# A graph kernel's first layer: merging the sorted edge rows four by four instead of two by two

## The edit

Rows are merged four by four: the four rows of a lane are two from either end, so that a lane has 8192 edges and a tile of 128 spans about half as many nodes. For this the merged pairs are sorted out further (`cleans`, eight full steps), rows are exchanged twice more, and the split on the partner row is done twice more. The window of a sum is 196 columns instead of 360, a part of 32 tiles (four groups) sums into one bank, where a half of 64 tiles (eight groups) went into three, and VectorE adds 64 parts of one bank instead of 32 halves of three banks. A lane's span of destination nodes is up to 288 instead of 160, so picked rows come as two times three bf16 parts and a rest: seven matmuls a tile instead of four. Five tiles of a group are picked instead of four, GpSimd gathers three instead of four, and may run five groups ahead. Counts, semaphores and the constants follow; a few semaphores nobody waits on become one.

```diff
-WIN0 = 360
-BANKS = 3
-STEP = 512 - WIN0
+WIN0 = 196
+BANK = 512
 RUNS = 4
 FINEST = 2
-REACH = (BANKS - 1) * STEP + 512
+CLEANEST = 8
 NOWHERE = 16384.0
 GROUP = 8
-FETCHED = (0, 2, 4, 6)
-GATHERS = (1, 3, 5, 7)
-KIND = (0, 1, 0, 1, 0, 1, 0, 1)
-FEATS = 16
-GATHERED = 4
-SUMMED0 = 18
-SPAN = 160
+FETCHED = (0, 1, 3, 4, 6)
+GATHERS = (2, 5, 7)
+KIND = (0, 0, 1, 0, 0, 2, 0, 1)
+FEATS = 24
+STAGED = 4
+AHEAD = 5
...
-SUMMED0 = 18
-SPAN = 160
+FETCHED = (0, 1, 3, 4, 6)
+GATHERS = (2, 5, 7)
+KIND = (0, 0, 1, 0, 0, 2, 0, 1)
+FEATS = 24
+STAGED = 4
+AHEAD = 5
+SUMMED0 = 9
+SPAN = 288
...
+MERGED = 4
+QUADS = P // MERGED
+TURNS = 3
+X_QUADS = [c for c in range(QUADS) if c % GROUP in FETCHED]
...
+    cleans = [(d, d) for d in (n // 2 >> i for i in range(n.bit_length())) if d >= CLEANEST]
     blocks = [(d, d) for d in (n // 2, n // 4, n // 8, P)]
     n_sort = len(stages)
+    n_clean = n_sort + len(cleans)
+    merges = stages + cleans + blocks
...
-        hot_of = [buf[:, i * WIN0:(i + 1) * WIN0] for buf in (g.keys, g.w_row, pad) for i in range(5)] + [far_keys[:, 0:WIN0]]
-        place_b = ctx.enter_context(nc.psum_tensor("place_b", [P, 512], F32))
-        got = ctx.enter_context(nc.psum_tensor("got", [P, 512], F32))
-        pre = ctx.enter_context(nc.psum_tensor("l0_pre", [P, 2, BANKS * 512], F32))
+        hot_of = [buf[:, i * WIN0:(i + 1) * WIN0] for buf in (g.keys, g.w_row) for i in range(GROUP)]
+        place_b = ctx.enter_context(nc.psum_tensor("place_b", [P, 2 * BANK], F32))
+        got = ctx.enter_context(nc.psum_tensor("got", [P, 2 * BANK], F32))
+        pre = ctx.enter_context(nc.psum_tensor("l0_pre", [P, 2, BANK], F32))
...
+            sp.wait_ge(low_made, n_clean)
+            sp.wait_ge(high_moved, n_clean)
+            for v in range(L):
+                sp.dma_start(far_keys[v:P:L, :], g.keys[3 - v:P:L, :]).then_inc(far_keys_in, 16)
+            sp.wait_ge(w_moved, 2 * n_clean)
+            for v in range(L):
+                sp.dma_start(far_w[v:P:L, :], g.w_row[3 - v:P:L, :]).then_inc(far_w_in, 16)
+            sp.wait_ge(keys_merged, 4)
+            for v in range(2):
+                sp.dma_start(far_keys[v:P:2, :], g.keys[1 - v:P:2, :]).then_inc(far_keys_in, 16)
+            sp.wait_ge(merged, 2)
+            for v in range(2):
+                sp.dma_start(far_w[v:P:2, :], g.w_row[1 - v:P:2, :]).then_inc(far_w_in, 16)
...
+                    for m in (2, 3):
+                        landed = (0, 0, 96, 128)[m]
+                        dve.wait_ge(far_keys_in, landed)
+                        nc.vector.scalar_tensor_tensor(swap[:], far_keys[:], -1.0, g.keys[:], ALU.mult,
+                                                       ALU.is_lt).then_inc(compared, 1)
+                        dve.wait_ge(compared, s + m)
+                        nc.vector.scalar_tensor_tensor(g.keys[:], far_keys[:], -1.0, g.keys[:], ALU.mult,
+                                                       ALU.min).then_inc(keys_merged, 1)
+                        dve.wait_ge(keys_merged, 2 * m - 1)
+                        if m == 2:
+                            nc.vector.tensor_scalar(g.keys[:], g.keys[:], g.cst[:, C_SIGN:C_SIGN + 1], None,
+                                                    ALU.mult).then_inc(keys_merged, 1)
+                        dve.wait_ge(far_w_in, landed)
+                        nc.vector.copy_predicated(g.w_row[:], swap[:], far_w[:]).then_inc(merged, 1)
+                        dve.wait_ge(keys_merged, m + 2)
+                        dve.wait_ge(merged, m)
...
-                nc.vector.tensor_scalar(near_hot[z][:], place[z][:], wanted, None, ALU.is_equal).then_inc(near_made, 1)
+                nc.vector.tensor_scalar(near_hot[z][0], place[z], wanted[0], None, ALU.is_equal)
+                nc.vector.tensor_scalar(near_hot[z][1], place[z], wanted[1], None, ALU.is_equal).then_inc(near_made, 1)
...
-                for b in range(BANKS):
-                    dve.wait_ge(added, h * BANKS + (2 * BANKS + b))
-                    to = g.acc[:, bass.ds(at + b * STEP, 512)]
-                    nc.vector.tensor_tensor(to, to, pre[:, s, b * 512:(b + 1) * 512], ALU.add).then_inc(added, 1)
+                dve.wait_ge(summed, h * GROUPS + (GROUPS + SUMMED0))
+                dve.wait_ge(added, h + 2)
+                to = g.acc[:, bass.ds(at, BANK)]
+                nc.vector.tensor_tensor(to, to, pre[:, s % 2, :], ALU.add).then_inc(added, 1)
...
-                                pool.wait_ge(summed, k * 2 + (SUMMED0 - 2 * (FEATS // NG) + 2))
-                                pool.sem_inc(pool_turn, 1)
+                                    pool.wait_ge(staged, (wd * PS + ws) * (3 * L * R) + t * (3 * L) + (3 * s + 3))
+                                pool.wait_ge(summed, k + (SUMMED0 - AHEAD + 1))
+                                pool.sem_inc(g.turn, 1)
                                 for m, i in enumerate(GATHERS):
-                                    slot = (j * NG + m) % FEATS
+                                    landing = (s * GROUPS + j) * NG + m
                                     c = j * GROUP + i
                                     pool.indirect_dma_start(
-                                        feat[:, slot, :], None, x,
-                                        bass.IndirectOffsetOnAxis(ap=id_of[s][:, c:c + 1], axis=0)
-                                    ).then_inc(feat_in[slot], 16)
-            pool.sem_inc(pool_turn, 1)
+                                        feat[:, landing % FEATS, :], None, x,
+                                        bass.IndirectOffsetOnAxis(ap=id_of[s % 2][:, c:c + 1], axis=0)
+                                    ).then_inc(feat_in[landing % FEATS], 16)
...
-                    for part in range(3):
-                        nc.tensor.matmul(to, near_hot[z][:, m * P:(m + 1) * P], x_near[:, a, part, :],
-                                         start=(part == 0), stop=False)
+                    for c in range(2):
+                        for part in range(3):
+                            nc.tensor.matmul(to, near_hot[z][c][:, m * P:(m + 1) * P], x_near[:, a, 3 * c + part, :],
+                                             start=(c == 0 and part == 0), stop=False)
...
-                    made = nc.tensor.matmul(pre[:, s, bass.ds(places[i], WIN0)], rows, hot_of[(j % 2) * GROUP + i],
+                        landing = (s * GROUPS + j) * NG + GATHERS.index(i)
+                        uses = PER * NG // FEATS
+                        pe.wait_ge(feat_in[landing % FEATS],
+                                   (w * R + t) * (16 * uses) + (16 * (landing // FEATS) + 16))
+                        rows = feat[:, landing % FEATS, :]
+                    made = nc.tensor.matmul(pre[:, s % 2, bass.ds(places[i], WIN0)], rows, hot_of[(j % 2) * GROUP + i],
                                             start=False, stop=(j == GROUPS - 1 and i == GROUP - 1),
                                             skip_group_check=True)
-                    if i % 4 == 3:
-                        made.then_inc(summed, 1)
+                made.then_inc(summed, 1)
```

More of the change, by code:

```diff
@@ L80 @@
 C_SWAP = C_TURN + P
-C_ROW = C_SWAP + P
+C_SWAP2 = C_SWAP + P
+C_ROW = C_SWAP2 + P
 C_UPPER = C_ROW + 1
 C_SIGN = C_UPPER + 1
-C_PLACE = C_SIGN + 1
-C_WANTED = C_PLACE + 2
-C_ALL = C_WANTED + 2
+C_FLIP = C_SIGN + 1
+C_PLACE = C_FLIP + 1
+C_WANTED = C_PLACE + 3
+C_ALL = C_WANTED + 3
 def wigner_121():
@@ L129, in constants @@
     c[:, C_SIGN] = 1.0 - 2.0 * (lane % 2)
[L130 to L134, removed]
+    c[:, C_FLIP] = np.array([1.0, -1.0, -1.0, 1.0])[lane % MERGED]
+    spare = lane < 3 * REST
+    for k in range(2):
+        c[:, C_PLACE + k] = k * P + lane
+        c[:, C_WANTED + k] = k * P + lane - CENTER
+    c[:, C_PLACE + 2] = np.where(spare, 2 * P + lane % REST, 2 * P)
+    c[:, C_WANTED + 2] = np.where(spare, 2 * P + lane % REST - CENTER, -1000)
     return c.astype(np.float32)
@@ L419, in _ @@
             dve.wait_ge(pairs_shown, 1)
-            extents, firsts, deltas = [pb[:, 1, k * PAIRS:(k + 1) * PAIRS] for k in range(3)]
-            for c in range(2):
+            extents, firsts, deltas = [pb[:, 1, k * QUADS:(k + 1) * QUADS] for k in range(3)]
+            for c in range(3):
                 place = g.cst[:, C_PLACE + c:C_PLACE + c + 1]
@@ L445, in _ @@
             pe.wait_ge(lanes_made, 1)
+            nc.tensor.matmul(pb[:, 0, 2:4], g.cst[:, C_SWAP2:C_SWAP2 + P], lanes[:, 2, :], start=True,
+                             stop=True).then_inc(lanes_mirrored, 1)
+            pe.wait_ge(lanes_made, 2)
             nc.tensor.matmul(pb[:, 0, 0:2], g.cst[:, C_SWAP:C_SWAP + P], lanes[:, 0, :], start=True,
@@ L503, in first_edges @@
     PS = g.SRC_PASSES
[L504 to L509, removed]
+    L = MERGED
+    GROUPS = QUADS // GROUP
+    NF, NG = len(FETCHED), len(GATHERS)
+    BATCHES = len(X_QUADS) // STAGED
+    COLS = QUADS + TURNS - 1
+    OFFS = P + L
+    PER = L * GROUPS
```

(110 more changed lines are left out.)

224 lines of the change are left out of this document (107 added, 117 removed).

## What the kernel has to compute

```python
edge_index = jnp.stack([src, dst])
# _L0_gnn_ref(x, edge_row=src, edge_col=dst, edge_vals=weight, W)
gathered = x[edge_col] * edge_vals[:, None]
pre_embed = jax.ops.segment_sum(gathered, edge_row, num_segments=N)
...
x = _layernorm(x + pre_embed @ W.T)
# _L1_gnn_ref: a tensor product of x[src] with edge_attr, summed by dst
summand = _tensor_product(x[i], edge_attr, [w0, w1, w2, w3, w4])
out = jax.ops.segment_sum(summand, j, num_segments=x.shape[0])
...
x = _layernorm(x + out / sqrt(10))
```

## Where the time went without the edit

| what | value |
|---|---|
| TensorE matmuls busy, whole span | 3713.8 us (70%) |
| VectorE, ScalarE, GpSimd busy, whole span | 2237.2, 1128.3, 3111.5 us |
| float32 sums of the first layer, mean of one | 466 to 491 ns (overlapping) |
| bf16 picks, mean of one | 220 ns (overlapping) |
| weight load for a bf16 pick, for a float32 sum, mean of one | 98 and 190 ns |
| VectorE one-hot of 360 columns, mean of one | 464 ns |
| GpSimd gather of the first layer, mean of one | 1053 ns |
| VectorE `adds`, 128x512, mean of one | 688 ns |

### Profiler output for the unedited kernel

The page is one execution under the profiler, slowest core; times in us unless marked ns, Lnnn a source line. Parts: engine busy times, 40 slices in busy tenths (PEclk is TensorE's granted clock), DMA queues, the critical chain, the costliest instruction groups (busy, mean ns, idle before and its releaser), DMA issues. The chain is left out here.

```text
span 5290.6 us, 70528 instructions
## 1 busy us (share of the span) xinstructions
PE 3713.8 (70%) x17795; PEld 2764.0 (52%) x17796; DVE 2237.2 (42%) x4407; ACT 1128.3 (21%) x1890; POOL 3111.5 (59%) x3160
## 2 busy tenths in 40 slices
PE   2113999999999999666766666665666666566665
PEld 1002666666666666454555555554555555455554
DVE  8997555555555555422222222222222222222224
ACT  3432333333333333200000000000000000000002
POOL 3201666666666666466666666666666666666663
PEclk6555999999999999666566677666666777776666
DMA  1000111111111111211111111111111111111112
GB/s 41 15 4 28 42 41 42 41 42 42 42 42 41 42 41 40 90 47 47 48 47 47 47 47 47 47 47 47 48 46 48 47 48 47 47 47 47 47 47 87
DMA packets 115386, 238.26 MB, mean 45 GB/s; under 512 B 54001, under 2 KB 54145, under 8 KB 114705
## 3 DMA queue, kind: packets, MB, share of 16 engines
q0 software_dynamic: 100784, 208.87, 15.2%
q1 hardware_dynamic: 9954, 20.54, 1.3%
q10 hardware_dynamic: 4608, 8.39, 0.4%
HBM read 227.09 MB, written 8.40 MB: 45 GB/s over the span
## 5 line engine op out<-in xcount | busy, mean ns | idle before, releaser
L1375 POOL DMA_INDIRECT feat<-x,ids x2048 | 1933.3, 944 | 1123.5 <-issue 574.5
L989 POOL DMA_INDIRECT l_feat<-in_x,id_of x1024 | 1078.8, 1053 | 748.6 <-issue 430.7
L1439 PE MATMUL quad<-attr_hot,feat 128*128 128x144 f32 x4096 | 1001.0, 399 | 536.6 <-issue 534.0
L1481 DVE TENSOR_TENSOR group<-group,quad 128x504 f32 (+1 forms) x512 | 347.2, 678 | 2190.7 <-remote 1195.0
L1439 PEld LDWEIGHTS quad<-attr_hot,feat 128*128 128x128 f32 x4096 | 830.5, 274 | 798.1 <-issue 797.8
L1446 PE MATMUL mixed<-group,mix 128*128 128x192 f32 x2304 | 639.9, 458 | 365.4 <-DVE group L1481 279.0
L1446 PEld LDWEIGHTS mixed<-group,mix 128*128 128x128 f32 x2304 | 598.0, 284 | 399.7 <-DVE group L1481 302.7
L1399 ACT CAST ids<-src_col 128x8 int32 x256 | 50.5, 197 | 2651.3 <-DMA feat<-x,ids 2564.5
L894 DVE TENSOR_SCALAR near_hot<-place,cst 128x512 bf16<-128x512 bf16 x256 | 90.9, 355 | 685.4 <-ACT place L725 667.2
L1431 PE MATMUL quad<-zero_bf 1*128 1x504 bf16 x512 | 248.3, 485 | 185.2 <-issue 184.5
L1467 DVE TENSOR_TENSOR attr_hot<-hot,attr_t 128x1152 f32<-128x1152 f32 x256 | 346.7, 1354 | 45.9 <-issue 15.6
(11 more groups left out here) (235 smaller groups left out, 3992.0 us busy)
## 6 DMA issues: line engine op xcount, KB each, us to landing
feat<-x,ids POOLq DMA_INDIRECT x2048
l_feat<-in_x,id_of POOLq DMA_INDIRECT x1024
attr_in<-in_edge_attr SPq DMA_DIRECT2D x129, 72.0 KB
norm_x<-in_x SPq DMA_DIRECT2D x16, 256.0 KB, 2.7
x<-norm_z ACTq DMA_DIRECT2D x16, 256.0 KB, 2.5
norm_x<-x SPq DMA_DIRECT2D x16, 256.0 KB, 2.8
out<-norm_z ACTq DMA_DIRECT2D x16, 256.0 KB, 2.4
l_feat<-in_x,node POOLq DMA_INDIRECT x64, 2.6
```

The lines of the kernel that those rows point to most:

```text
L989: pool.indirect_dma_start(feat[:, slot, :], None, x, bass.IndirectOffsetOnAxis(ap=id_of[s][:, c:c + 1], axis=0)).then_inc(feat_in[slot], 16)
L1375: pool.indirect_dma_start(feat[:, t, :], None, x1, bass.IndirectOffsetOnAxis(ap=ids[t // H][:, t % H:t % H + 1], axis=0),).then_inc(feat_i ...
L1439: nc.tensor.matmul(bank[:, :, bass.ds(off, WIN)], feat[:, t, :], attr_hot[t // H][:, t % H, :, :], start=False, stop=(t % Q == Q - 1), ski ...
L1481: nc.vector.tensor_tensor(to, to, quad[:, q, 0:NA * QUAD_WIN].rearrange("p (m n) -> p m n", m=NA), ALU.add).then_inc(quad_added, 1)
```

## Expected

The prediction took TensorE to bound the loop, busy for 1629.41 of 1650 us. From 5296.5 us it took 275 for shorter groups and added 71 for the sort, giving about 5092 us, range 5030 to 5175 us.

## On the chip

Run time went up by 0.7%.

With the change the kernel takes 5332.93 us (median of 8 executions, 5331.79 to 5340.35), against 5296.98 us for the kernel before beside it (8 executions). The ratio is 1.007, 95% interval 1.0059 to 1.0081: 0.7% slower. 5092 us had been forecast, with 5030 to 5175 us as the range.

What follows compares the result with a forecast made beforehand.

Steps and rivals of the forecast that it cites:

- the price of the matmuls: TensorE's loop: a group of eight tiles takes 5.0 to 5.2 us instead of 6.18; 256 groups save 275 us.
- the sort: On VectorE, ahead of everything: eight full steps 51 us, two more splits with transfers and sign flips some 20, about 71 more.
- the opposite case that was named: TensorE's loop: weight loads no longer hide behind shorter matmuls, 7.4 us a group, near 5610 us; slower had chance 0.06.
- that the loop would stay bound by TensorE's busy time: In the loop, TensorE was busy 1629.41 of 1650 us; the other engines were to stay below its 5.0 to 5.2 us group.
- that it does not matter when GpSimd gathers: GpSimd in the loop: three gathers of 1053 ns plus gaps stay below TensorE's group time; their place was given no cost.

## Review

### Why the prediction was wrong

**The main cause.** The change is slower because GpSimd's gathers hold up the signal by which TensorE tells that a group's picked rows are ready. In the changed kernel that signal came 2.5 us late (median) in 189 of 256 groups and up to 4.95 us late, and nearly always shortly after a burst of gathers had ended. ScalarE's copy of the picked rows waits for it, the next picks wait for that copy (44.4 us of TensorE's time between 700 and 1900 us), and where the signal was held longest TensorE's sums slowed down as well (73.8 us); together these are 118 of TensorE's 144 idle us there. Without the gathers in the loop, all 256 signals came within 0.02 us and the kernel took 5101 us in place of 5333. With every gather kept, but its start tied to the signal two groups back, it took 5110 us, 0.9647 of the kernel before (0.9631 to 0.9663), on the same matmuls.

The traces also suggest why the kernel before was spared. In both kernels a burst usually begins 0.97 us into a slot (the time from one group's first spread to the next group's). Before the change the last pick ended at 1.28 us, inside the first gather, and of 68 signals recorded in such groups none was late. With five spreads and 35 picks it ended at 2.4 to 3.0 us; where that fell inside the second or a later gather of a burst, 174 of 174 signals were late. This is read from the traces: no run moves the pick alone.

**Right: the price of the matmuls.** The prediction made a group of eight tiles 5.0 to 5.2 us, from 5 spreads and 35 picks at 62 ns and eight sums at 0.34 us. Without the gathers the usual group took 5.01 us, and 5.40 where a matmul first clears a bank.

**Right: the sort.** Eight more steps and two more exchanges were put at 71 us; the merging ended 74.7 us later.

**Right: the opposite case that was named.** It was feared that weight loads would no longer hide behind shorter matmuls. They hid: sixteen passes of the sums ran 0.166 us apart with a load of 0.19 us for each. (The 5610 us that this case was priced at leave out the sort's 71 us; with them it is 5680.)

**Wrong: that the loop would stay bound by TensorE's busy time.** This is the step that failed. The prediction took each of the other engines by its busy share ("the other engines stay below that") and found room: three gathers of 1053 ns on GpSimd, some 3.2 us of passes on ScalarE, in a slot of 5 us. The shares were right; GpSimd was busy for 729 of 1650 us in the stretch of the loop. But room by share says nothing of the chain inside one group: last pick, signal, copy, next pick. In the changed kernel there are some 2.9 us of TensorE's work (16 passes at 0.166 us, 0.28 us of spreads) between a group's last pick and the next picks, and 0.7 us of them go to the copy. A signal later than about 2.2 us, by this estimate, is therefore paid for by TensorE. In the kernel before TensorE waited for the copy for 2.9 us in all between 700 and 1900 us, against 44.4 us with the change.

**Wrong with it: that it does not matter when GpSimd gathers.** The prediction priced the gathers by their length alone and put their place in the slot at nothing. GpSimd was let go by the end of a group's sums, so a burst of three gathers (0.95 us each with 0.3 us between them) began 0.97 us into a slot and ended near 4.4 us, well behind the last pick. At the start of each part (32 tiles, four groups) it waited for ScalarE's staging, the copies of the part's row numbers and weights (275 us of a stretch of 1200 us), then did six in a row; behind these the signal was 4.4 us late (median). Of 61 groups with a signal over 3.5 us late, 59 have gaps in the sums; of the other 195, two.

**The sum.** Forecast: 275 us less in the loop, 71 more in the sort. Measured with the change: 32 less (1629.7 to 1597.8 us) and 75 more. Measured with the bursts moved: 257 less (1629.7 to 1373.0 us) and 75 more, or 5296.5 - 257 + 75 = 5115 us by the same sum, beside 5110 us on the clock. A smaller term that the prediction put at nothing is the jump back of TensorE's longer loop body: 14 stops of about 2.0 us, 28 us in all, with the change and with the bursts moved alike. They are gone with the body halved.

**What was ruled out as the main cause.** The loading of instructions was the first theory: the changed loop body is longer, and 161 packets were loaded where 16 had been. With the body halved it was 17 packets, and the kernel still took 5321.72 us; in the kernel before, a body of two rounds loaded 105 packets and took 5295.22 us, no longer than before (5294.17). The Trainium skill, "Runtime: NRT & Kernel Launch", section "Instruction fetch mechanics", says that an engine streams its instructions in blocks and that crossing into the next block is mostly hidden. For the kernel before, the trace agrees: 89 packets more, and no time. The stops at the jump back of the changed kernel go with its long body; whether TensorE waits there for instructions is not shown. VectorE's addition of a part (5322.53 us without it) and the matmul that follows the picks (5355.92 us with a tiny one put in) did not move the signals either.

**What stays open.** That the signal is prompt without the gathers and late with them is shown; by what path they act is not, nor whether it is their issue on GpSimd or the transfers that they start. In the run without gathers TensorE's waits for their landing were gone too, and no run gathers rows that nobody waits for. The semaphore that the change puts in place of several is still raised in that run, so it alone does not hold the signal. Nor do gathers hold every signal: in the changed kernel, those of the last sums and of the spreads rose within 0.5 us while a burst was under way in 62 and 36 groups, and in the kernel before the signal of the picks rose within 0.5 us in 71 recorded groups with a burst under way. Of that kernel's 256 signals of the picks 168 are not recorded. And with the bursts moved 212 of 255 signals were still over 0.5 us late: what that run shows is that the delay costs little once it is short enough, not that it is gone.

### What to carry to other kernels

A short busy time on an engine does not make it harmless: look at where in the slot its burst lies, and at which hand-overs it ends beside. When a tuned loop loses work that covered its hand-overs, follow one group through signal, copy and next use, and count how late each may be before the bound engine stands still; here it was some 2.2 us in a slot of 5. And an idle time put down to "remote", with the named producer long done, is a reason to set the rise of its semaphore beside what every other engine does at that moment.

### What was not expected of the hardware

A semaphore that TensorE's matmul raises can come through microseconds after the matmul's end: with GpSimd's gathers in the loop at a median of 2.5 us and at most 4.95 us in 189 of 256 groups, and within 0.02 us in 256 of 256 groups without them. Two engines that waited for it went on within 0.03 us of its rise, ScalarE in all 189 late groups and VectorE in 174 of them, so it is the signal that is late, not a reader. The rise followed the end of the last gather by 0.7 to 1.0 us in 122 groups of the changed kernel (three gathers in a burst) and in 207 groups of the one with its bursts moved. The Trainium skill, "Perfetto Trace Analysis", section "Tensor Engine Instruction (MATMUL, LD_WEIGHTS)", says that a matmul's end in a profile is estimated and that its semaphore update goes out once PSUM has acknowledged the bytes. Without the gathers the estimated end and the update coincide in the trace, within 0.02 us; with them the two stand apart. As the end is estimated, the traces do not tell whether the picks' results were late too or their signal alone.

TensorE itself slows behind a signal that is held long: in one group, after thirteen passes, most of them 0.166 us apart, the next three came 0.72 to 0.81 us apart, with idle time that the profile calls "issue" (73.8 us in 1200 us, and 1.1 us once the bursts were moved). Why it does is not shown.
